# Second attention of a two-layer block: plain fp32 products in place of three products of upper and lower parts

## The chip, the cores and the metric

The program runs on one core of a Trainium2 chip. The metric is the device time of one execution in microseconds. Lower is better.

## What is computed

The reference takes 8 sequences of 256 tokens with 256 features in fp32. Layer 0 normalises them, runs an attention with 32 heads and a mixture of 8 experts, and adds the product of the two. Layer 1 does the same with another attention, of 16 heads with 64 slots each, and 16 experts. The change is in the attention of layer 1. For one sequence (`hs` is 256x256, H = 16, DK = 128, M = 64) it is, cut to what matters:

```python
q = rope(hs @ Wq.T); k = rope(hs @ Wk.T); v = hs @ Wv.T      # per head 256 x 128
s = clip(hs @ Ws1.T @ Ws2.T + bs2, -32, 32)                  # per head 256 x 64
z = cumlogsumexp(s, axis=tokens); es = exp(s); enz = exp(-z)
A = where(mask, q @ k.T * DK ** -0.5, 0)
ok = enz * (A @ es)
qv = softmax(ok)
W2 = where(mask, (qv * enz) @ es.T, 0)
o = W2 @ v
g = hs @ Wg.T
o_g = o * rsqrt(mean(o * o) + EPS) * g_norm_weight * (g * sigmoid(g))
out = o_g @ Wo.T
```

## The kernel before, in words

The stages follow each other: attention 0 (to about 450 us), experts 0 (to about 650 us), attention 1 (to about 1795 us), experts 1 (to the end). Attention 1 is written out engine by engine in `pe_slots`, `act_slots`, `dve_slots` and `pool_slots`. Each engine has its own queue and works it off in order; semaphores (`wait_ge`, `then_inc`) tie them together. There is no planner: the order on each engine is the order of the calls.

The loops: `t` runs over the 8 sequences (turns). Turn 0 has a part "before" and a part "first", the turns 1 to 6 are a hardware loop on TensorE, ACT and DVE, turn 7 is a part "last". On POOL all turns are written out. Within a turn `pp` runs over 8 pairs of heads, with work of three pairs interleaved: of the pair ahead (`ahead`: scores of slots, queries and keys, values and gates, running sum), of this pair (`now`: scores, reading and writing of slots, mixing of values) and of the pair behind (`behind`: normalising and gating of the outputs, turning them, projection). In `pair` of `pe_slots` TensorE's order is: scores of this pair (L1309), slot scores of the next (L1246, L1247), queries and keys of the next even head (L1269), reading of slots (L1295 to L1297), values and gates of the even head (L1282), turning of the outputs of the pair behind (L1344), running sum (L1252, L1255), queries and keys of the odd head (L1269), projection (L1355), turning (L1325), half of the odd head's values and gates (L1282), writing of slots (L1290, L1291), the other half, mixing of values (L1295 to L1297).

The products with weights, the running sum and the projection are made with operands of type fp32r in two parts: the upper part is what a copy to fp32r leaves, the lower part the rest. Three products then make one: upper by upper, upper by lower, lower by upper (`TERMS`). The running sum has constant weights and takes two. The parts are made for every head and every turn:
- tokens: upper on ACT (`next_tokens`, L1424), lower on DVE (`lower_x`, L1560)
- weights of queries and keys: upper on ACT (`upper_qk`, L1442), lower on POOL (`lower_qk`, L1661)
- weights of values and gates: upper on ACT (`upper_vg`, L1455), lower on DVE for odd heads (`lower_vg`, L1542) and on POOL for even ones (`lower_vg`, L1665)
- exponentials: a second exponential on ACT (L1436), lower on POOL (`lower_es`, L1673)
- output weights: upper on ACT with the factor g_half (`upper_wo`, L1449), lower on DVE (`lower_wo`, L1553)
- turned outputs: upper on ACT (L1498), lower on DVE (`lower_og`, L1547)

Around them: ACT copies the queries and keys from PSUM (`copy_qk`, L1459), DVE and POOL make the rotation (L1526 on DVE; L1650 and L1656 on POOL), ACT squares the outputs (L1486), POOL makes the reciprocal of the root mean square from them (`rms`, L1680 to L1685), DVE applies it with the gates (`gated`, L1580), multiplies what was read from the slots (L1602), takes the maximum (L1606), subtracts it (oks, L1609), and masks scores and weights (`keep`, L1538). TensorE may start the queries and keys of a head only when DVE's L1526 has read the bank of the head before. In the turns 1 to 7 POOL also sends rows of tokens to the experts with indirect DMAs (`pool_scatter`, L469): two in each of the pairs 1 to 4, at the end of the pair, and in turn 7 four more in each of the pairs 6 and 7. In turns 0 and 1 DVE has the routing of layer 1 beside its pairs.

Ahead of the stage, `pe_blocks0` calls the part "before", with the queries and keys of head 0, ahead of the last tiles of the router of layer 1 (L853, L861; DVE normalises their tokens in L1067 and copies their logits in L1073). At the end SP loads the expert weights of layer 1 over the weights of the attention as these come free (L2042, L2046).

## Time and profile before

| | us |
|---|---|
| median of 3 runs (2112.66 to 2121.35) | 2117.23 |
| the profiled execution | 2119.67 |
| span of its profile, first to last instruction | 2117.9 |
| TensorE busy in it | 1901.4 (90%) |
| VectorE (DVE) busy | 1418.3 (67%) |
| ScalarE (ACT) busy | 999.4 (47%) |
| GpSimd (POOL) busy | 1010.4 (48%) |

The span is one execution of the program. Busy time is the union of an engine's instructions; the ends of matmuls are modelled, so a busy TensorE (PE) is not TensorE at its peak. PEld is TensorE's weight load. Times in a row are microseconds from the start of the span unless marked ns, and L with a number is the line of the kernel. What stands in square brackets behind a row is the idle time of the engine just ahead of it and what ended it; "issue" is time in which it waited for nothing that the profile shows.

### The profile page before, as it was taken

The page shows a single profiled execution, that of the slowest core. Times are in us where ns is not written, and L with a number is a line of the kernel's source. Part 1 is how long each engine was busy: PE and PEld are TensorE (multiplying, and loading weights), DVE is VectorE, ACT ScalarE, POOL GpSimd, SP SyncE. Part 2 cuts the span into 40 slices and gives each one's busy share as a digit, 9 for nine tenths or more (in the row PEclk, how much of TensorE's full clock was granted, in tenths as well). Part 3 has the DMA queues.
Part 4 walks back from the last instruction along what each step waited for, and adds up shares of the span by engine and source line. Part 5 has one row for each costly group of instructions (what it writes and reads, how often), then busy time and mean ns, then how long its engine had stood idle before and what let it go on. Part 6 is the DMA issues. An engine that isn't in the chain of part 4 may idle for free.

```text
span 2117.9 us, 38348 instructions
## 1 busy us (share of the span) xinstructions
PE 1901.4 (90%) x13358; PEld 1534.4 (72%) x13358; DVE 1418.3 (67%) x2947; ACT 999.4 (47%) x3170; POOL 1010.4 (48%) x1048
## 2 busy tenths in 40 slices
PE   6999999999996988889898898988998987999986
PEld 4767666756565878888888888888888886666654
DVE  5777777743365897777787777877877775333356
ACT  3656554633332544555455454554545543333322
POOL 2000001310164875777777777877787874000056
PEclk9999999999997998999999999999999998999998
DMA  9500000123421000000000000000000223233234
GB/s 349 174 1 2 1 2 16 54 98 95 149 68 63 1 6 1 11 16 2 16 11 11 16 1 16 11 7 16 6 16 11 83 69 117 90 95 94 93 116 129
DMA packets 73643, 112.88 MB, mean 53 GB/s; under 512 B 9248, under 2 KB 63648, under 8 KB 70784
## 3 DMA queue, kind: packets, MB, share of 16 engines
q1 hardware_dynamic: 64112, 84.28, 11.8%
q0 software_dynamic: 9216, 25.18, 3.7%
q8 instruction: 118, 1.93, 0.4%
q10 hardware_dynamic: 144, 1.05, 0.1%
q14 instruction: 53, 0.43, 0.1%
HBM read 62.77 MB, written 47.71 MB: 52 GB/s over the span
## 4 chain that ended last, share of the span: by engine, by line
PE 56%; DVE 18%; POOL 12%; issue 7%; ACT 4%; DMA 2%; POOLq 0%; DVEq 0%; SPq 0%; ACTq 0%
PE ps L1269 6%; PE ps L1355 5%; PE ps L1282 5%; PE ps L1762 4%; PE ps L607 4%; PE ps L591 3%; PE ps L626 3%; DVE work L1580 3%; POOL xg L469 3%; PE ps L1781 2%; PE ps L870 2%; POOL work L1957 2%; PE ps L1290 2%; POOL work L1682 2%; DVE work L1526 2%
## 5 line engine op out<-in xcount | busy, mean ns | idle before, releaser
L1269 PE MATMUL ps<-split 128*128 128x256 f32 x1536 | 224.6, 299 | 84.3 <-DVE work L1526 71.0
L1269 PEld LDWEIGHTS ps<-split 128*128 128x128 f32 x1536 | 206.2, 203 | 91.8 <-issue 77.2
L1282 PE MATMUL ps<-split 128*128 128x256 f32 x1536 | 238.0, 299 | 0.0
L1282 PEld LDWEIGHTS ps<-split 128*128 128x128 f32 x1536 | 201.8, 196 | 7.7
L1650 POOL TENSOR_TENSOR work<-work,rope 128x512 f32<-128x512 f32 x128 | 183.2, 1431 | 33.9 <-ACT work L1459 33.2
L1957 POOL DMA_INDIRECT work<-yg,work x64 | 62.7, 980 | 257.5 <-DMA yg<-work 237.1
L469 POOL DMA_INDIRECT xg<-work x96 | 95.5, 994 | 171.2 <-PE ps L597 155.8
L1661 POOL TENSOR_TENSOR split<-weights,split 128x512 fp32r<-128x512 f32 x128 | 165.6, 1294 | 10.5 <-ACT split L1442 10.5
L1656 POOL TENSOR_TENSOR work<-work 128x512 f32<-128x512 f32 x128 | 164.7, 1287 | 5.1
L710 ACT ACTIVATE work<-ps,work 128x128 f32<-128x128 f32 x256 | 95.5, 373 | 150.3 <-DVE work L809 148.3
L748 DVE COPY work<-ps 128x384 f32<-128x384 f32 x256 | 129.7, 547 | 9.0 <-PE ps L607 8.9
L1538 DVE TENSOR_TENSOR work<-ps,keep_w 128x384 f32<-128x384 f32 x128 | 65.4, 552 | 87.9 <-PE ps L1291 87.9
L712 ACT ACTIVATE work<-ps,work 128x256 f32<-128x256 f32 x256 | 122.4, 478 | 0.0
L1355 PE MATMUL ps<-split 128*128 128x256 f32 x768 | 117.1, 309 | 3.4 <-DVE split L1547 3.4
L1309 PE MATMUL ps<-work 64*128 64x256 f32 (+1 forms) x1024 | 103.5, 343 | 15.2 <-issue 14.0
L1355 PEld LDWEIGHTS ps<-split 128*128 128x128 f32 x768 | 111.3, 219 | 4.2 <-issue 4.2
L1894 DVE SCALAR_TENSOR_TENSOR work<-work,ps 128x176 f32<-128x176 f32 (+1 forms) x95 | 34.9, 368 | 116.1 <-ACT work L1845 116.1
L241 POOL TENSOR_TENSOR work<-work,minus_half 128x2 f32<-128x2 f32 (+1 forms) x13 | 2.6, 203 | 230.3 <-DVE work L228 230.2
L1630 DVE RECIPROCAL work<-ps 128x256 f32<-128x256 f32 x64 | 111.8, 1747 | 0.0
L1580 DVE SCALAR_TENSOR_TENSOR work<-ps,work 128x128 f32<-128x128 f32 x256 | 71.8, 342 | 59.6 <-POOL work L1685 59.5
L607 PE MATMUL ps<-ident,work 128*128 128x128 f32 x768 | 108.0, 276 | 3.6 <-DVE work L748 3.6
L1495 ACT ACTIVATE work<-work 128x256 f32<-128x256 f32 x64 | 26.7, 417 | 176.4 <-DVE work L1609 176.4
(235 smaller groups left out, 5105.2 us busy)
## 6 DMA issues: line engine op xcount, KB each, us to landing
work<-xg SPq DMA_DIRECT2D x118, 128.0 KB, 2.2
yg<-work SPq DMA_DIRECT2D x118, 128.0 KB, 1.7
xg<-work SPq DMA_DIRECT2D x6, 2048.0 KB, 17.4
weights<-in_w SPq DMA_DIRECT2D x8, 1024.0 KB, 9.1
weights<-in_f SPq DMA_DIRECT2D x8, 1024.0 KB, 4.8
weights<-in_f SPq DMA_DIRECT2D x1, 4864.0 KB, 15.3
weights<-in_wo SPq DMA_DIRECT2D x1, 2048.0 KB, 8.3
xn<-work SPq DMA_DIRECT2D x8, 256.0 KB, 2.1
```

Source lines behind the costliest of these rows:

```text
L469: pool.indirect_dma_start(out=rows, out_offset=bass.IndirectOffsetOnAxis(ap=self.index[:, k, c:c + 1], axis=0), in_=src, in_offset=None).t ...
L607: last = pe.transpose(ps[:, 4 + hh, k * P:(k + 1) * P], prob[:, s % RING, hh, k * P:(k + 1) * P], ident[:, :])
L712: act.activation(pr[:, P:BLK], sc[:, 0:SEQ], ACT.Exp, bias=nmax[:, s % RING, 1, hh:hh + 1], accum_out=total[:, bb, 1, h:h + 1]).then_inc(e ...
L748: dve.tensor_copy(probT[:, s % 2, hh, :], ps[:, 4 + hh, 0:BLK]).then_inc(probT_ready.sem, 1)
L1269: last = pe.matmul(ps[:, 2, which * SEQ:(which + 1) * SEQ], w_qk[:, wp, at:at + P], x1_split[:, xp, kc, :], start=n == 0 and kc == 0, stop ...
L1282: last = pe.matmul(ps[:, 3, c * 2 * DK:(c + 1) * 2 * DK], x1_split[:, xp, kc, c * P:(c + 1) * P], w_vg[:, wp, kc * 2 * DK:(kc + 1) * 2 * D ...
L1355: last = pe.matmul(ps[:, 7, c * D:(c + 1) * D], og_split[:, gp, hh, c * P:(c + 1) * P], w_out[:, wp, hh, :], start=h == 0 and c == 0 and n ...
L1580: last = dve.scalar_tensor_tensor(og[:, hh, c, :], ps[:, 6, at:at + P], comb[:, c, hh:hh + 1], gate[:, (2 * pp + hh) % 4, c, :], ALU.mult, ...
L1630: dve.reciprocal(enz[:, n % 2, :, :].rearrange("p c n -> p (c n)"), ps[:, 0, SEQ:2 * SEQ])\
L1650: pool.tensor_tensor(qk[:, h % 4, :, :], raw[:, h % 2, :, :], rope[:, 0, :].unsqueeze(1).broadcast_to([P, 2, SEQ]), ALU.mult).then_inc(rot ...
L1656: pool.tensor_tensor(qk[:, h % 4, :, :], qk[:, h % 4, :, :], rot_s[:, h % 2, :, :], ALU.add)\
L1661: pool.tensor_tensor(w_qk[:, 1, :], w1(h, 0, 2 * KC * DK), w_qk[:, 0, :], ALU.subtract).then_inc(qk_lower.sem, 1)
```

## The change

The operands of type fp32r go, with all that makes them: the three products of `TERMS` become one plain fp32 product of the weights and the tokens themselves, the running sum takes its constant matrix and the exponentials themselves, and the projection takes the turned outputs and the output weights. The factor g_half moves from the output weights to the copy of the turned outputs on ACT. The memory that the parts took is given back. Waits for the parts become waits for what lies behind them: the turned tokens, the loaded weights, the exponentials. SP's loads at the end wait for the products that read the old weights (`vg_done`, `out1_done`) instead of for the lower parts, and `out1_done` now counts every pair.

```diff
@@ running_sum, queries_keys, values_gates, project (TensorE)
-                pe.wait_ge(es_lower.sem, es_lower.at(t, pp + 1))
-                for n in range(2):
-                    pe.matmul(ps[:, 0, SEQ:2 * SEQ], tri_r[:, :], es_split[:, n, :], start=n == 0, stop=False,
-                              skip_group_check=True)
-                for n in range(2):
-                    last = pe.matmul(ps[:, 0, SEQ + P:2 * SEQ], ones_r[:, :], es_split[:, n, 0:P], start=False, stop=n == 1,
-                                     skip_group_check=True)
-                last.then_inc(cum_done.sem, 1)
+                pe.wait_ge(es_ready.sem, es_ready.at(t, pp + 1))
+                pe.matmul(ps[:, 0, SEQ:2 * SEQ], keep_w[:, 0:P], es_both[:, pp % 2, 0:SEQ], start=True, stop=False,
+                          skip_group_check=True)
+                pe.matmul(ps[:, 0, SEQ + P:2 * SEQ], keep_w[:, P:2 * P], es_both[:, pp % 2, 0:P], start=False, stop=True,
+                          skip_group_check=True).then_inc(cum_done.sem, 1)
...
-                    pe.wait_ge(x1_lower.sem, x1_lower.at(t, h // NH1 + 1))
-                pe.wait_ge(qk_lower.sem, qk_lower.at(t, h + 1))
+                    pe.wait_ge(norm1.xT_ready.sem, norm1.xT_ready.at(t, KC * (h // NH1 + 1)))
+                if h % 2 == 0:
+                    pe.wait_ge(w1_loaded[h // 2 % PAIR1], 16)
...
-                    for n, (wp, xp) in enumerate(TERMS):
-                        for kc in range(KC):
-                            at = (which * KC + kc) * P
-                            last = pe.matmul(ps[:, 2, which * SEQ:(which + 1) * SEQ], w_qk[:, wp, at:at + P],
-                                             x1_split[:, xp, kc, :], start=n == 0 and kc == 0,
-                                             stop=n == len(TERMS) - 1 and kc == KC - 1)
+                    for kc in range(KC):
+                        last = pe.matmul(ps[:, 2, which * SEQ:(which + 1) * SEQ], w1(h, (which * KC + kc) * P, P),
+                                         xT[:, kc, :], start=kc == 0, stop=kc == KC - 1)
...
-                    for n, (wp, xp) in enumerate(TERMS):
-                        for kc in range(KC):
-                            last = pe.matmul(ps[:, 3, c * 2 * DK:(c + 1) * 2 * DK], x1_split[:, xp, kc, c * P:(c + 1) * P],
-                                             w_vg[:, wp, kc * 2 * DK:(kc + 1) * 2 * DK], start=n == 0 and kc == 0,
-                                             stop=n == len(TERMS) - 1 and kc == KC - 1)
+                    for kc in range(KC):
+                        last = pe.matmul(ps[:, 3, c * 2 * DK:(c + 1) * 2 * DK], xT[:, kc, c * P:(c + 1) * P],
+                                         w1(h, 2 * KC * DK + kc * 2 * DK, 2 * DK), start=kc == 0, stop=kc == KC - 1)
...
-                        for n, (wp, gp) in enumerate(TERMS):
-
-                            last = pe.matmul(ps[:, 7, c * D:(c + 1) * D], og_split[:, gp, hh, c * P:(c + 1) * P],
-                                             w_out[:, wp, hh, :], start=h == 0 and c == 0 and n == 0,
-                                             stop=h == NH1 - 1 and n == len(TERMS) - 1, skip_group_check=True)
-                if pp == PAIR1 - 1:
-                    last.then_inc(out1_done.sem, 1)
+                        last = pe.matmul(ps[:, 7, c * D:(c + 1) * D], ogT[:, hh, c * P:(c + 1) * P],
+                                         weights[:, W1O + h * D:W1O + (h + 1) * D], start=h == 0 and c == 0,
+                                         stop=h == NH1 - 1, skip_group_check=True)
+                last.then_inc(out1_done.sem, 1)
@@ act_slots (all calls of upper_qk, upper_vg, upper_wo go; next_tokens becomes norm1.act_all)
-                act.activation(es_both[:, pp % 2, :], s_clip, ACT.Exp)
-                act.activation(es_split[:, 0, :], s_clip[:, 0:SEQ], ACT.Exp).then_inc(es_ready.sem, 1)
+                act.activation(es_both[:, pp % 2, :], s_clip, ACT.Exp).then_inc(es_ready.sem, 1)
...
-                    act.copy(og_split[:, 0, :, :].rearrange("p a b -> p (a b)"), ps[:, 1, :]).then_inc(og_upper.sem, 1)
+                    act.activation(ogT.rearrange("p a b -> p (a b)"), ps[:, 1, :], ACT.Copy, scale=g_half[:, 0:1])\
+                       .then_inc(ogT_ready.sem, 1)
@@ dve_slots (all calls of lower_vg, lower_og, lower_wo, lower_x go)
-                    lower_wo(pp - 1)
                     gated(pp - 1)
...
-                if behind:
-                    lower_og(pp - 1)
                 if ahead:
                     gates(2 * n)
-                    lower_vg(2 * n + 1)
                     rotate(2 * n + 1)
@@ pool_slots (all calls of lower_es, lower_qk, lower_vg go)
-                    lower_es(pp + 1)
-                    lower_qk(2 * pp + 3)
                     rotate(2 * pp + 2)
...
-                if further:
-                    lower_qk(2 * pp + 4)
-                    lower_vg(2 * pp + 4)
@@ SP
-                sp.wait_ge(qk_lower.sem, qk_lower.at(SEQ_END, 2 * pp + 2))
-                sp.wait_ge(vg_lower.sem, vg_lower.at(SEQ_END, 2 * pp + 2))
+                sp.wait_ge(vg_done.sem, vg_done.at(SEQ_END, 2 * pp + 2))
...
-                sp.wait_ge(wo_lower.sem, wo_lower.at(SEQ_END, pp + 1))
+                sp.wait_ge(out1_done.sem, out1_done.at(SEQ_END, pp + 1))
```

## Rows read from the trace of the kernel before

**Rows 1.** The page: engines (busy us, share, instructions); chain by engine.

```profile
PE 1901.4 (90%) x13358; PEld 1534.4 (72%) x13358; DVE 1418.3 (67%) x2947; ACT 999.4 (47%) x3170; POOL 1010.4 (48%) x1048
...
PE 56%; DVE 18%; POOL 12%; issue 7%; ACT 4%; DMA 2%; POOLq 0%; DVEq 0%; SPq 0%; ACTq 0%
```

**Rows 2.** Source view of L1247: ns min/median/max, first and last start in us.

```profile
L1247 PE MATMUL ps<-s_split x64: 331/331/523, 680.4 to 1752.3; 96*128 96x256 f32 x64
```

**Rows 3.** Windows: length, busy us PE, PEld, DVE, ACT, POOL, TensorE clock, DMA, GB/s.

```profile
680.45:871.92 191.47, 166.83 (x1280) 156.88 (x1280) 156.81 (x308) 94.80 (x259) 134.07 (x128) 0.91 0.01 3
871.92:1752.30 880.38, 784.59 (x6343) 736.50 (x6342) 664.78 (x1257) 466.33 (x1290) 685.88 (x695) 0.96 0.06 20
...
1094.89:1109.45 14.56, 14.25 (x123) 13.52 (x123) 11.90 (x24) 9.41 (x29) 12.32 (x13) 1.00 0.00 1
```

**Rows 4.** TensorE's waits from 680 to 1753 us: in total, times, longest.

```profile
PE ps L1269 <- DVE work L1526: 70.2, 55, 1.9
PE ps L1344 <- DVE work L1580: 16.0, 28, 1.3
PE ps L1309 <- issue: 14.0, 5, 3.0
PE ps L1295 <- DVE work L1538: 11.7, 7, 3.1
```

**Rows 5.** Timeline of a quick pair: start us, us, engine, line, operation, tiles, shape, count.

```profile
1094.95 1.51 PEld L1269 LDWEIGHTS ps<-split 128*128 128x128 f32 x12
...
1096.39 0.31 PEld L1295 LDWEIGHTS ps<-work 128*128 128x128 f32 x2
...
1099.34 0.51 DVE L1609 TENSOR_TENSOR work<-work 128x256 f32<-128x256 f32 x1
...
1100.59 1.66 PE L1269 MATMUL ps<-split 128*128 128x256 f32 x12 [0.31 <-DVE work L1526]
```

**Rows 6.** Timeline, two streams of plain fp32 products in attention 0.

```profile
28.76 1.89 PE L528 MATMUL ps<-weights,work 128*128 128x256 f32 x8
...
131.20 3.62 PE L652 MATMUL ps<-weights,work 128*128 128x256 f32 x16
```

**Rows 7.** Timeline of a pair without scatters.

```profile
1112.11 0.39 PE L1297 MATMUL ps<-work 128*128 128x64 f32 x2
...
1113.51 1.02 DVE L1609 TENSOR_TENSOR work<-work 128x256 f32<-128x256 f32 x1
...
1115.28 1.67 PE L1269 MATMUL ps<-split 128*128 128x256 f32 x12 [0.45 <-DVE work L1526]
```

**Rows 8.** Timeline of a pair with scatters.

```profile
1160.90 0.96 POOL L469 DMA_INDIRECT xg<-work  x1 [0.30 <-issue]
...
1165.54 1.40 DVE L1609 TENSOR_TENSOR work<-work 128x256 f32<-128x256 f32 x1
...
1167.68 1.67 PE L1269 MATMUL ps<-split 128*128 128x256 f32 x12 [1.90 <-DVE work L1526]
...
1171.42 1.27 POOL L1656 TENSOR_TENSOR work<-work 128x512 f32<-128x512 f32 x1
...
1174.78 1.28 POOL L1665 TENSOR_TENSOR split<-weights,split 128x512 fp32r<-128x512 f32 x1 [0.83 <-ACT split L1455]
...
1175.98 0.37 ACT L1486 ACTIVATE work<-ps,work 128x128 f32<-128x128 f32 x1
```

**Rows 9.** Timeline ahead of the stage.

```profile
664.66 1.37 DVE L1067 TENSOR_SCALAR work<-x_res,work 128x256 f32<-128x256 f32 x1 [0.93 <-POOL work L1125]
...
666.03 2.90 PE L1269 MATMUL ps<-split 128*128 128x256 f32 x12 [11.65 <-POOL split L1661]
...
677.67 0.19 DVE L1073 COPY work<-ps 128x32 f32<-128x32 f32 x1 [0.66 <-PE ps L861]
```

**Rows 10.** Timeline of SP's queue at the end; source view of L1762 (first expert products).

```profile
1761.86 3.25 SPq L2046 DMA_DIRECT2D weights<-in_f  x6
...
L1762 PE MATMUL ps<-weights,work x316: 459/459/558, 1794.9 to 2014.7; 128*128 x158
```

## What the change should do to the time, worked out ahead

> **What bounds the kernel now.** I read the page first, then the stage, then single pairs of heads. The page has TensorE busy for 90% of the span and on 56% of the chain that ended last [rows 1], but that busy share counts modelled ends, so it does not tell whether TensorE sets the pace of the second attention. The stage does. Slot scores of a pair of heads (L1247) are computed 64 times, from 680.45 to 1752.30 us [rows 2, 3]: 63 intervals in 191.47 + 880.38 = 1071.85 us, a mean of 17.0. The quickest steady interval, from 1094.89 to 1109.45, is 14.56 us, of which TensorE is busy for 14.25 [rows 3] and waits for the rest, 0.31 [rows 5]; so 14.25 us is the work that TensorE has in a full pair, and where nothing else holds it, it sets the pace. The other intervals are longer, for two reasons. TensorE waits: 70.2 us in 55 places for the DVE rotation L1526, 16.0 in 28 for the gated outputs L1580, 11.7 in seven for the masked scores L1538, and 14.0 in five for its own loop [rows 4]. And its clock is granted at 0.91 up to 871.92 us and at 0.96 after [rows 3]; between the levels 1.2 and 2.4 GHz that is 18% and 8% of those stretches at the lower one, costing half of 34 us and half of 70 us, so 17 and 35 us.
>
> Who holds TensorE is seen in a pair with scatters [rows 8]. POOL's subtraction L1665, which waits for ACT's upper parts, starts at 1174.78, when its last rotation had ended at 1172.69; behind it on POOL stand two scatters (L469, 0.96 us and 0.30 of issue each), and behind these the rms steps, which DVE's gated outputs and then oks (L1609) and the rotation L1526 wait for. oks moreover takes 1.40 us there, against 0.51 in the quick pair [rows 5, 8]. At the end TensorE stands 1.90 us before the queries and keys of the odd head.
>
> **The plain product.** The code of `values` (L528) makes 4 plain fp32 products of 128x128 by 256 columns per call, and the profile has 8 records for them, in 1.89 us; the 8 products of L652 are 16 records in 3.62 us [rows 6]. So a product is two records, and eight more records take 1.73 us: 0.216 a record, 0.432 a product. A product of parts is one record, three make one product: twelve records from 1094.95 to 1096.39 [rows 5], 0.120 each, 0.360 a product. The plain form is therefore dearer on TensorE by 0.072 a product, although it is one instruction of the program in place of three.
>
> **The change, part by part.**
> (1) TensorE work. A full pair has two groups of queries and keys, two of values and gates and one projection, each four products: 4 x 0.072 = 0.288, five times 1.44 us. The running sum was four records, at 0.12 each 0.48 at most; now it is a plain product of 256 columns, 0.432, and one of 128, estimated at half, 0.216: +0.17. Together +1.61 a pair. 61 full intervals give 98.2, and the two first ones, which have no projection, 1.03 and 1.32: +101 us. All of it lies on the path where TensorE is not waiting.
> (2) The splitting itself: on ACT the copies of upper parts and the second exponential, on DVE the lower parts of values, output weights and outputs, on POOL those of queries, keys, values and exponentials. Taken alone these free engines that TensorE does not wait for as busy engines, so I count them at nothing but through the waits:
> (3) The wait for L1526. With L1665 gone, the scatters follow the last rotation, which ended at 1172.69: two take 2.5 us, to 1175.2, and ACT's last square, which the rms steps need, starts only at 1175.98 [rows 8]. So the rms steps wait for ACT, not for POOL's queue, as they do in pairs without scatters. There [rows 7] the read of slots ends at 1112.11 + 0.39 = 1112.50 and TensorE goes on at 1115.28 after a wait of 0.45: the DVE chain between takes 2.78, with 1.02 for oks, and TensorE's own way 2.33. After the change TensorE's way is 2.33 + 0.29 + 0.17 = 2.79 and the chain 2.78, or 2.27 if oks takes 0.51. oks took more where POOL's L1661 or L1650 ran beside it; L1661 is removed and L1650 then starts earlier, right after the rms steps. So nothing to 0.5 us of slack: the wait falls from 70 to about 2. If oks stays at 1.40, 0.37 is left in each of 55 places, 20 us (the bound used below).
> The Trainium skill, SBUF — State Buffer, Who interferes with whom, says that a VectorE instruction with two SBUF inputs contends with a GpSimd instruction that reads SBUF; by that, the 1.40 turns into 0.51 only where POOL is clear of oks. The pair of 1.40 and 0.51 agrees with it.
> (4) The wait for L1580 (16.0) sits before the turning of outputs, which comes 0.58 later after the rms steps (queries, keys, values and gates are each dearer by 0.29) and whose cause, rms late on POOL, is gone: 0. The wait for L1538 (11.7) is DVE's routing work in the first turns: TensorE comes 0.29 later and DVE's part ahead of it moves with the half group of values by 0.15: 0.44 less in seven places, so 3 less, 9 left. The loop's own 14.0 stays. Together 68 + 16 + 3 = 87 us fewer of waiting.
> (5) The clock. It fell where TensorE had stood still. After 871.92 most of that standing goes: of 35 us some 5 stay, at the five loop turns. Before 871.92 the routing waits stay, and so do the 17. So -30; bounds: 0 if nothing is given back, -52 if all is.
> (6) Small waits between pairs, the first pair's two waits for POOL (L1269 and L1309): 2 less.
> Sum of the stage: 101 - 87 - 30 - 2 = -18.
> (7) Ahead of the stage. The queries and keys of head 0 wait 11.65 us for POOL's lower part, queued behind layer 0's last normalisation; then they take 2.90 at the lower clock (666.03), and only then come the last five router tiles, whose logits DVE has copied at 677.67 [rows 9]. Now this group needs only the turned tokens and runs within the wait. The tiles wait for DVE's last L1067, done at 666.03 by itself. At least the 2.90 leave the path; at most 4.9, with one tile's pass and a shorter L1067. I take 4.5.
> (8) Moved waits. SP's loads of expert weights now wait for vg_done and out1_done, later by up to a pair; queued behind them are only the token loads. The last six loads left at 1761.86, and the first expert product, which needs them, came at 1794.9 [rows 10]: 33 us of cover against one pair, so nothing; were it gone, some 10 us. In the last two pairs the projections are dearer by 0.29 and the lower part of outputs is gone: nothing.
>
> Sum: -18 - 4.5 = -22.5. The profiled execution took 2119.67 us (span 2117.9), 2.4 over the median of the runs, 2117.23. So 2097 for such an execution, and 2095 as a median.
>
> **Rivals.**
> Contention stays: DVE and POOL still meet in oks, and 0.37 to 0.45 are left in 55 places, 20 to 25 us. For: L1650 took its place beside oks already in the scatter pairs. Against: it then starts some 1.5 us before oks. 2095 + 23 = 2118, no change.
> Slower: a plain product costs four of the 0.120 steps, 0.480, in place of 0.432, when groups follow each other with other weights each time. 0.048 x 20 products in 62 pairs is +60: 2155. It decides from 0.45 us a product on (forecast gone at +22). Against: L528 and L652 are such streams, with new weights for every product. The Trainium skill, FP8 and Floating Point Precision, TensorE Precision Notes, has true FP32 as four passes through the array, and by passes alone four stand against three: 2155 too. The measured ratio is 0.432 to 0.360, so the rows speak for 1.2, not 1.33.
> Slower also if the scatters still hold the rms steps: all of (3) to (5) stays, 2095 + 117 = 2212. It needs POOL later by over 0.8 us, plus the 0.58 by which ACT's squares come later.
> More gain: the clock stays up in the first turns and at the loop too (-22): 2073.
>
> **How the numbers follow.** Forecast 0.62, own range 2082 to 2106. Contention 0.17, four steps 0.08, scatters 0.03, more gain 0.10. Over 0.5%, 10.6 us, is about what a measurement of this kernel can tell from no change; below 2106.6 lie nearly all of the forecast and the larger gain: faster 0.70, same 0.19, slower 0.11. The range, 2072 to 2120, takes in the contention and the larger gain and leaves out the slower rivals.
>
> **What would show it.** Per step: (1) groups of 8 records in 1.73 us from first to first, and full pairs of 15.9 us; (3) the wait of TensorE for L1526 near nothing, oks at 0.5, L469 ended before the last square; (4) L1580 not among TensorE's waits; (5) a granted clock near 0.99 after 872 us; (7) slot scores first at about 675 us. Wrong if pairs stay over 16.3 us, or if TensorE's waits name ACT (gates, the turned outputs), whose queue I take to have room.

## The result, and the profile after

| | before | after |
|---|---|---|
| median | 2118.07 us (10 runs, 2112.66 to 2128.72) | 2055.24 us (9 runs, 2049.49 to 2061.04) |
| span of the profiled execution | 2117.9 | 2053.4 |
| slot scores of a pair, first and last start | 680.45, 1752.30 | 671.2, 1690.7 |

The ratio of the times is 0.9701, with an interval of 0.9683 to 0.972: 3.0% faster, 63 us where 22 were forecast. The changed kernel lies below the low end of the range, 2072.

The page of the changed kernel: engines, the queue of TensorE's instructions, the chain by engine. It answers to [rows 1].

```profile
PE 1953.3 (95%) x12078; PEld 1512.7 (74%) x12078; DVE 1208.2 (59%) x2746; ACT 820.3 (40%) x2777; POOL 701.1 (34%) x792
...
q8 instruction: 69, 1.13, 0.2%
...
PE 82%; DVE 6%; POOL 5%; issue 2%; DMA 2%; ACT 2%; POOLq 0%; DVEq 0%; SPq 0%; ACTq 0%
```

TensorE is busy for longer (1953 us against 1901) in a span that is 64.5 us shorter, and the chain runs through it for 82% in place of 56%.

The source view of the slot scores (now L1218), and the windows of the stage, cut behind the same pair as in [rows 3], with one steady pair. They answer to [rows 2, 3].

```profile
L1218 PE MATMUL ps<-s_split x64: 330/333/522, 671.2 to 1690.7; 96*128 96x256 f32 x64
```

```profile
671.15:862.35 191.20, 179.78 (x1072) 153.55 (x1072) 126.46 (x277) 63.28 (x193) 80.20 (x86) 0.94 0.01 4
862.35:1690.60 828.25, 827.36 (x5302) 722.61 (x5301) 493.61 (x1096) 323.64 (x972) 434.32 (x484) 1.00 0.06 19
...
1070.31:1086.04 15.73, 15.73 (x103) 13.78 (x103) 9.04 (x21) 6.73 (x23) 7.21 (x9) 1.00 0.00 0
```

The first stretch, with the routing, is as long as before (191.20 against 191.47). All of the stage's gain lies in the second: 828.25 against 880.38, at a clock of 1.00 in place of 0.96. There TensorE is busy for all but 0.9 us, and a pair takes 15.73; only the last one of a turn, in which TensorE also turns the tokens of the next sequence, takes 17.42.

TensorE's waits in the stage, all that there are. They answer to [rows 4], whose first three lines (the rotation, the gated outputs, its own loop: 100.2 us) have no successor here; the masked scores, L1257 for L1295, are left with 7.7.

```profile
PE ps L1257 <- DVE work L1461: 7.7, 5, 2.7
PE ps L1217 <- DVE s_split L1466: 5.1, 2, 2.7
PE ps L1271 <- POOL work L1547: 1.0, 1, 1.0
```

The timeline of a pair with scatters, in the order of time; it answers to [rows 8].

```profile
1106.14 0.42 DVE L1505 TENSOR_TENSOR work<-work 128x256 f32<-128x256 f32 x1
1106.48 0.68 DVE L1449 TENSOR_TENSOR work<-ps,rope 128x512 f32<-128x512 f32 x1
...
1107.83 1.89 PE L1236 MATMUL ps<-work,weights 128*128 128x256 f32 x8
...
1109.56 1.89 PE L1316 MATMUL ps<-weights,work 128*128 128x256 f32 x8
...
1113.21 1.05 POOL L445 DMA_INDIRECT xg<-work  x1 [0.17 <-issue]
...
1114.57 0.97 POOL L445 DMA_INDIRECT xg<-work  x1 [0.30 <-issue]
...
1117.42 0.20 POOL L1554 TENSOR_TENSOR work<-work,minus_half 128x4 f32<-128x4 f32 x1 [1.89 <-ACT work L1415]
```

oks (L1505) takes 0.42, the rotation ends at 1107.16, and TensorE starts the queries and keys at 1107.83 without a wait: 0.67 us of slack. From there to the projection it is 1.73 us for eight records. The second scatter ends at 1115.54; POOL then waits 1.89 us for ACT's squares.

The head of the stage; it answers to [rows 9]. TensorE now waits for DVE's tokens (L1048 copies the logits, the last of them at 668.41), and the queries and keys of head 0 are done before.

```profile
661.12 0.66 PE L829 MATMUL ps<-ident,work 128*128 128x128 f32 x2 [8.24 <-DVE work L1048]
...
668.41 0.19 DVE L1048 COPY work<-ps 128x32 f32<-128x32 f32 x1 [0.66 <-PE ps L837]
```

Where the 64.5 us of the span went: the stage 52.4 (1071.85 to 1019.45; forecast 18); the head 5.5 (from the last tile's L879, now L855, to the first slot scores 34.7 and 29.2; forecast 4.5); behind the last slot scores 2.8 (365.6 and 362.8; forecast 0); and 3.8 before L855, in code that the change does not touch (645.76 and 641.96). That last part is the difference of two executions, whose TensorE clock in layer 0 differs by 0.01 (0.98 and 0.99). The 2.8 go with the splitting: of all kernels here, the three that do the whole splitting in every turn take 365.6 to 367.2 behind the last slot scores, and the other eight 361.7 to 363.4. So the question is the stage, 34 us beyond the forecast.

### The profile page after: what moved, and what is told of

Its sections match the earlier page's. It is cut to its first block, busy times and chain, and to the rows that moved or that the text cites. A ratio compares the mean times of both kernels' runs of the same rounds, so it can differ in the third digit from the quotient of the medians.

```text
span 2053.4 us, 34683 instructions
## 1 busy us (share of the span) xinstructions
PE 1953.3 (95%) x12078; PEld 1512.7 (74%) x12078; DVE 1208.2 (59%) x2746; ACT 820.3 (40%) x2777; POOL 701.1 (34%) x792
## 4 chain that ended last, share of the span: by engine, by line
PE 82%; DVE 6%; POOL 5%; issue 2%; DMA 2%; ACT 2%; POOLq 0%; DVEq 0%; SPq 0%; ACTq 0%
PE ps L1245 11%; PE ps L1236 10%; PE ps L1316 5%; PE ps L1631 5%; PE ps L1271 4%; PE ps L583 4%; PE ps L567 3%; PE ps L602 3%; PE ps L1259 3%; PE ps L1258 3%; PE ps L1257 3%; PE ps L1650 2%; POOL work L1826 2%; PE ps L846 2%; PE ps L1252 2%
## 5 line engine op out<-in xcount | busy, mean ns | idle before, releaser
L1245 PE MATMUL ps<-weights,work 128*128 128x256 f32 x1024 | 268.6, 396 | 0.0
L1236 PE MATMUL ps<-work,weights 128*128 128x256 f32 x1024 | 244.3, 382 | 0.0
L1245 PEld LDWEIGHTS ps<-weights,work 128*128 128x128 f32 x1024 | 183.5, 194 | 25.6
L1236 PEld LDWEIGHTS ps<-work,weights 128*128 128x128 f32 x1024 | 186.5, 191 | 21.5 <-DVE work L1449 0.8
L686 ACT ACTIVATE work<-ps,work 128x128 f32<-128x128 f32 x256 | 95.2, 372 | 147.5 <-DVE work L785 146.6
L1449 DVE TENSOR_TENSOR work<-ps,rope 128x512 f32<-128x512 f32 x128 | 87.8, 686 | 85.7 <-ACT work L1393 85.7
L1316 PE MATMUL ps<-weights,work 128*128 128x256 f32 x512 | 124.6, 387 | 2.0 <-ACT work L1426 2.0
L1316 PEld LDWEIGHTS ps<-weights,work 128*128 128x128 f32 x512 | 99.3, 194 | 16.7 <-ACT work L1426 2.8
L1398 ACT COPY work<-ps 128x256 f32<-128x256 f32 x128 | 47.1, 368 | 154.7 <-PE ps L1245 154.7
L1631 PE MATMUL ps<-weights,work 128*128 x316 | 106.8, 460 | 0.6 <-ACT work L1708 0.6
L1415 ACT ACTIVATE work<-ps,work 128x128 f32<-128x128 f32 x256 | 90.4, 365 | 42.0 <-PE ps L1259 41.8
L1456 DVE SCALAR_TENSOR_TENSOR work<-work,ps 128x256 f32<-128x256 f32 x128 | 50.7, 396 | 95.6 <-ACT work L1401 95.5
L1393 ACT COPY work<-ps 128x512 f32<-128x512 f32 x128 | 74.8, 584 | 76.7 <-PE ps L1236 76.0
```

Source lines behind the costliest of these rows:

```text
L1236: last = pe.matmul(ps[:, 2, which * SEQ:(which + 1) * SEQ], w1(h, (which * KC + kc) * P, P), xT[:, kc, :], start=kc == 0, stop=kc == KC - 1)
L1245: last = pe.matmul(ps[:, 3, c * 2 * DK:(c + 1) * 2 * DK], xT[:, kc, c * P:(c + 1) * P], w1(h, 2 * KC * DK + kc * 2 * DK, 2 * DK), start=kc ...
L1316: last = pe.matmul(ps[:, 7, c * D:(c + 1) * D], ogT[:, hh, c * P:(c + 1) * P], weights[:, W1O + h * D:W1O + (h + 1) * D], start=h == 0 and ...
L1631: last = pe.matmul(ps[:, 2 + b % 2, 0:GUW], xb4T[:, b % 2, kc * P:(kc + 1) * P], experts1[:, bass.ds(offset[b] + kc * GUW, GUW)], start=kc ...
```

## Experiments

### 1 and 2. Each half of the change alone

The theory (most of the miss is TensorE's stand at its own loop, that is, its idle time at the jump back to the loop's start, which the shorter loop body takes away) and its rivals (the stand hung on other engines, or the chain over DVE sets the pace) were first told apart by a square: TensorE's products of either form, with the splitting and without.

Three products, no splitting:

```diff
@@ ACT
-                act.activation(es_split[:, 0, :], s_clip[:, 0:SEQ], ACT.Exp).then_inc(es_ready.sem, 1)
-                    upper_qk(2 * pp + 3)
-                    upper_vg(2 * pp + 3)
...
@@ DVE
-                    lower_og(pp - 1)
-                    lower_vg(2 * n + 1)
...
@@ POOL
-                    lower_es(pp + 1)
-                    lower_qk(2 * pp + 3)
...
@@ TensorE
-                pe.wait_ge(qk_lower.sem, qk_lower.at(t, h + 1))
+                pe.wait_ge(qk_lower.sem, 1)
...
```

> The kernel before with TensorE's instructions as they were (three products of parts, running sum of four) and the splitting left out: upper and lower parts are made once, of head 0 and turn 0, and all later products use them; the lower parts of the outputs are zero and the parts of the exponentials constant. So everything that is computed from these is of other numbers. ACT, DVE and POOL then have about what they have in the changed kernel, TensorE what it had before. Theory (what was missed in the forecast is mostly TensorE's stand at its own loop, which hangs on the length of TensorE's loop body, 976 weight loads and 976 products a turn before, 816 of each after): the waits for L1526 and L1580 go as they went in the changed kernel, but the stand of 2.5 to 3.0 us at the jump of TensorE's loop stays in all five turns, 14 us, and so do about 49 instruction packets between 870 and 1600 us. Sum: 61 full pairs of 14.25, 23 for the first two, 36 of other waits and low clock that the changed kernel still has, 14 of stand and some 5 of clock behind it: a stage of 947 in place of 1071.85, so 2118 - 125 - 2 = about 1991. Rival 1, the stand hangs on the length of the other engines' loops or on the waits in the pairs: it goes, 1972. Rival 2, without the splitting a pair of 14.25 is too short for the chain over DVE: 0.3 to 0.45 us before L1526 stay in 55 places, about 2010.

Plain products, splitting kept: the kernel before with the products of the changed kernel (here those of queries and keys) behind the old waits.

```diff
                 pe.wait_ge(qk_lower.sem, qk_lower.at(t, h + 1))
...
-                    for n, (wp, xp) in enumerate(TERMS):
...
+                    for kc in range(KC):
+                        last = pe.matmul(ps[:, 2, which * SEQ:(which + 1) * SEQ], w1(h, (which * KC + kc) * P, P),
+                                         xT[:, kc, :], start=kc == 0, stop=kc == KC - 1)
```

> The kernel before with TensorE's plain products of the changed kernel, but all of the splitting still done on ACT, DVE and POOL, and still waited for. The output projection leaves out the factor g_half and reads the upper parts of the turned outputs alone. Theory: TensorE's work is that of the changed kernel, +93 us; the stand at its loop goes with its shorter loop body, -14 and some 5 of clock; the waits for L1526 shrink only by what TensorE comes later, 0.46 in each of 55 places, -25, and those for L1580 by 0.58 in 28 places, -11; with them some 10 of clock. 2118 + 93 - 19 - 25 - 11 - 10 = about 2146. Rival 1: TensorE coming later is enough to take all of the waits away, the splitting itself cost nothing: 2065 or less. Rival 2: the waits move along unshortened: about 2190. The stand at the loop separately: theory none, and about 5 instruction packets in the turns of the loop; rival, 14 us still.

| median, us | splitting done | no splitting |
|---|---|---|
| three products of parts | 2115.49 (before, same chip) | 1989.65 |
| one plain product | 2153.58 | 2055.24 |

The ratios to before are 0.94 [0.9355, 0.9445] and 1.0186 [1.0139, 1.0234]. The splitting costs 126 us beside three products and 98 beside plain ones, though no engine that does it is busy for more than 67%. The plain products by themselves lose: 38 us with the splitting left in, 66 without. The four corners are not alike, though: three have the stand at TensorE's loop (14.0, 13.7 and 12.7 us), the changed kernel has none. With its twin of section 4, which has the stand again (2069.42), the splitting costs 84 us beside plain products, and the plain form loses 80 without the splitting. The change gains because it trades the dearer product for the waits.

Three products without splitting: TensorE's waits, a pair's window, and TensorE's instruction packets from 860 to 1500 us (packets, MB, share).

```profile
PE ps L1310 <- issue: 13.7, 5, 3.1
```

```profile
980.70:994.76 14.06, 14.06 (x124) 13.44 (x123) 9.26 (x21) 5.79 (x18) 9.25 (x11) 1.00 0.06 20
```

```profile
q8 instruction: 49, 0.80, 0.5%
```

The stand at TensorE's loop is all there, 13.7 us, and 1989.65 is near the theory's 1991. In part that is luck: the full pair is 14.06, not 14.25 (more on that below), which is 12 us less in 61 pairs, and the rest of the stage, 948.2 us in all for the theory's 947, is longer by as much.

Plain products with the splitting: TensorE's waits, and its instruction packets from 900 to 1640 us.

```profile
PE ps L1264 <- DVE work L1515: 48.8, 32, 1.6
PE ps L1301 <- issue: 12.7, 5, 2.8
PE ps L1287 <- DVE work L1527: 9.4, 5, 2.8
```

```profile
q8 instruction: 47, 0.77, 0.4%
```

The waits for the rotation shrank as expected (70.2 to 48.8; they are left in the pairs with scatters alone), and the sum came out near, 2154 for 2146. That is luck, since the theory took the stand and its clock, 19 us, away, and the stand stayed: 12.7 us, with a loop body of 1723 instructions against the 1692 of the changed kernel, which has none. So the length of the body was not the whole reason.

### 3. A longer loop in the changed kernel

```diff
                     for kc in range(KC):
+                        for _ in range(12):
+                            pe.wait_ge(s2_lower, 1)
                         last = pe.matmul(ps[:, 2, which * SEQ:(which + 1) * SEQ], w1(h, (which * KC + kc) * P, P),
```

> The changed kernel with 384 more semaphore instructions in a turn of TensorE's loop (12 waits on a long satisfied semaphore ahead of each product of queries and keys, two to an instruction); nothing of the computation is changed. TensorE's loop body is then 816 + 816 + some 60 + 384, longer than that of the kernel before. Theory: the stand at the jump of the loop is back, 2.5 to 3.0 us at the first product of the first pair (the scores) in each of the five turns 2 to 6, and instruction packets flow again, about 45 in the turns of the loop against 5: +14 us, up to 5 more for the clock behind it. What the extra instructions cost by themselves shows in the other pairs, against 15.73 us: nothing where they are hidden behind the products, up to 48 x 0.044 = 2.1 us a pair (the duration of the small instructions on TensorE's load queue in the experts' rows) where they are not. Rival: the stand came from elsewhere (waits for parts, loops of ACT, DVE or POOL); then the first pair of a turn is as long as the others, and the time is 2055 plus what the instructions cost.

2093.25 us, ratio 0.9893 [0.9863, 0.9923]. TensorE's wait at the first scores of a turn, and its packets from 880 to 1620 us:

```profile
PE ps L1273 <- issue: 12.7, 5, 3.0
```

```profile
q8 instruction: 54, 0.88, 0.5%
```

The stand is back in the five turns 2 to 6, and nowhere else. The 48 semaphore instructions themselves cost 0.17 us a pair (15.90 in place of 15.73), but in the first pair of a turn some 1.3 (17.07 to 17.19); no run shows why.

### 4 and 5. The same bodies, shifted

Two kernels whose loop bodies are not touched: the changed kernel, and the one with the splitting kept. Only instructions of TensorE ahead of the stage are added (two waits make one instruction).

```diff
                 slot_rank(0, RANK_BANK)
                 queries_keys(0)
+                for _ in range(128):
+                    pe.wait_ge(s2_lower, 1)
```

> The changed kernel with 64 more semaphore instructions of TensorE ahead of the stage, behind the queries and keys of head 0, where TensorE then stands 8.2 us for the router's tokens anyway. The loop body is the same, 1692 instructions, and nothing of the computation is changed. In the run with the splitting kept, a body of 1723 instructions stood at its jump as before, so the length alone does not decide it. Counted in packets of 16384 bytes (256 instructions of 64) from the start of TensorE's program, the body touches 9 packets in the kernel before (2043 instructions), 9 with three products and no splitting, 8 with the splitting kept and 9 in the long loop, which are just the packets fetched per turn in their traces; in the changed kernel it touches 7 and none is fetched. Shifted by 64 it touches 8. Theory (what counts is how many packets the body touches; 7 stay, 8 do not): the stand at the first scores of a turn is back, five times 2.4 to 3.0 us, with 8 packets a turn, and some 0 to 1.5 of clock behind each: 2055 + 13 + 4 = about 2072. Rival (the length of the body counts, between 1692 and 1723): no stand, 2055.

```diff
                 slot_rank(0, RANK_BANK)
+                for _ in range(2 * 190):
+                    pe.wait_ge(s2_lower, 1)
                 queries_keys(0)
```

> The kernel with TensorE's plain products and the splitting kept, with 190 more semaphore instructions of TensorE ahead of the stage, where it stands 11 us for POOL's lower part. The loop body is the same, 1723 instructions, and touches 7 packets of 256 instructions in place of 8. As there, the projection leaves out g_half and the lower parts of the outputs. Theory (packets touched): the stand at the jump, 12.7 us, goes, with it the lower clock of the pairs behind it, about 5, and hardly a packet is fetched in the loop: 2154 - 18 = about 2136. Rival (length of the body, or the splitting): 2154, the stand as it was.

Shifted: 2069.42 us, ratio 0.9788 [0.9735, 0.9841]. TensorE's wait at the first scores, and its packets from 870 to 1600 us:

```profile
PE ps L1271 <- issue: 13.4, 5, 2.9
```

```profile
q8 instruction: 49, 0.80, 0.5%
```

Behind the same pair as above, the stage takes 846.6 us in place of 828.3, at a clock of 0.99: the stand of 13.4 and 5 more for the clock.

Splitting kept, shifted: 2142.6 us, 11 less than unshifted. The intervals of the two ratios overlap (1.0135 [1.0076, 1.0193] here), so the gain rests on the traces, in which the stand is gone. Its waits for the rotation, the one place where the added instructions stand, and its packets from 880 to 1620 us:

```profile
PE ps L1264 <- DVE work L1517: 48.8, 32, 1.7
PE ps L1264 <- issue: 18.8, 1, 18.8
```

```profile
q8 instruction: 6, 0.10, 0.1%
```

64 instructions that cost nothing where they stand bring the stand of 13.4 us into the changed kernel; 190 take the 12.7 away from the other (and cost 18.8 ahead of the stage, of which some 11 had been waiting anyway, which is why 11 and not 18 were gained). What decides is where the body lies and not its length alone; counted in packets of 256 instructions, it is how many of them the body touches. The count in the expectation of the shifted kernel is not right throughout: the fetches of a turn are 9 also for the bodies of 1723 and of 1692 shifted, and 10 for the long one. The rule that fits all is in the expectation of the last run below.

The Trainium skill, Runtime: NRT & Kernel Launch, Instruction fetch mechanics, has 2048 instructions for TensorE, refilled in blocks of 16 KiB (256 instructions), and a fetch ahead of any taken branch whose target is not in the current window of two pages. The packets of 16384 bytes and the stand behind the jump agree. The sizes do not: 2048 instructions are eight blocks, but bodies of 1692, 1723 and 1789 instructions were fetched again in every turn where they touched eight; and with a window of two pages every body here would be fetched again, but these three were not where they touched seven. The measurement decides.

### 6. POOL beside DVE

```diff
                 if ahead:
+                    if part != "first":
+                        pool.tensor_tensor(pool_extra, rope_lo, rope_hi, ALU.subtract)
                     rotate(2 * pp + 2)
```

> The changed kernel with one subtraction of 128x512 on POOL put back in each pair, where L1661 was: behind the rms steps and ahead of the first rotation. It works on constants and writes a tile that nobody reads; nobody waits for it. It moves POOL's first rotation of a pair about 1.3 us later, so that it lies beside DVE's subtraction of the maximum (oks, 0.42 us in the changed kernel, 1.05 in the median before). Theory 1 (the two contend, which the forecast held for the cause of the 1.40): oks takes 1.0 to 1.4 us again; the slack of 0.63 us between the rotation L1449 and TensorE's next queries and keys is used up, and TensorE waits 0 to 0.4 in each pair: 2055 to 2080. Theory 2 (only POOL's queue counted): oks stays at 0.42 and TensorE waits for nothing, 2055. The Trainium skill, SBUF - State Buffer, Who interferes with whom, would have it as theory 1.

```diff
+                        for n in range(2):
+                            pool.tensor_tensor(pool_extra[:, n, :], rope_lo, rope_hi, ALU.subtract)
```

> The changed kernel with two subtractions of 128x512 on POOL in each pair where there was one in the run before; they work on constants and nobody waits for them. With one, POOL's first rotation still ended 0.33 us ahead of oks, so that nothing lay beside it; where the one subtraction did lie beside a DVE operation of 128x256 with two inputs in the first turns (L385), this took 1.52 us in place of 0.43. With two, POOL's first rotation lies beside oks in every pair. Theory 1 (a DVE operation with two inputs from SBUF stands while POOL's runs): oks takes 1.3 to 1.5 us in place of 0.42, the slack of 0.63 ahead of TensorE's queries and keys is overdrawn by 0.3 to 0.5 in each pair, 62 x 0.4 = 25 us, and the routing of the first turns costs 5 to 10 more: about 2087. Theory 2 (POOL's queue alone): oks 0.42, no wait for the rotation, about 2061 as with one.

One subtraction: 2061.24 us, ratio 0.9745 [0.9701, 0.9788]. It fitted into POOL's gap, its rotation ended before oks, and oks stayed at 0.42; so it told nothing of oks. But in the first turns it met DVE's L385. Source view of that line (ns min/median/max), then the timeline of the meeting:

```profile
L385 DVE TENSOR_TENSOR work<-work x4: 426/1522/1524, 748.7 to 807.9; 128x256 f32<-128x256 f32 x4
```

```profile
748.65 1.26 POOL L1572 TENSOR_TENSOR work<-rope 128x512 f32<-128x512 f32 x1
...
748.67 1.52 DVE L385 TENSOR_TENSOR work<-work 128x256 f32<-128x256 f32 x1
```

Two subtractions: 2071.62 us, ratio 0.9801 [0.9748, 0.9854]. Source view of oks, then POOL's rotation and oks in one pair:

```profile
L1507 DVE TENSOR_TENSOR work<-work x64: 424/1108/1239, 685.4 to 1726.3; 128x256 f32<-128x256 f32 x64
```

```profile
1115.38 1.27 POOL L1543 TENSOR_TENSOR work<-work,rope 128x512 f32<-128x512 f32 x1
...
1115.85 1.08 DVE L1507 TENSOR_TENSOR work<-work 128x256 f32<-128x256 f32 x1
```

oks takes 1.11 in the median in place of 0.42 as soon as POOL's rotation lies beside it: started 0.47 us into POOL's 1.27, it ends 0.28 behind it. That is theory 1. The Trainium skill, SBUF — State Buffer, Who interferes with whom, says the same of a VectorE instruction with two SBUF inputs, and these rows agree. Its price at the end is smaller than expected, at most 0.23 us in a pair (15.96 for 15.73) and not 0.4: most of the 0.66 us fits into the slack.

### 7 and 8. A version that beats both

The square shows what is left: 66 us, if TensorE could have its three products without the splitting. The weights are the same in all turns, and the room that the change gave back holds the lower parts of the queries' and keys' weights of 12 heads.

```diff
@@ POOL, in turn 0
+                        pool.tensor_tensor(w_low[:, h, :], w, w_low[:, h, :], ALU.subtract).then_inc(w_step, 1)
+                        pool.wait_ge(w_step, h + 1)
+                        pool.tensor_tensor(weights_r[:, w1_head(h):w1_head(h) + 2 * KC * DK], w, w_low[:, h, :], ALU.subtract).then_inc(parts_ready, 1)
@@ TensorE, ahead of the stage
+                for _ in range(352):
+                    pe.wait_ge(s2_lower, 1)
@@ TensorE, heads 0 to 11 from turn 1 on
+                        for n, (wp, xp) in enumerate(TERMS):
+                            for kc in range(KC):
+                                at = (which * KC + kc) * P
+                                w = w_low[:, g, at:at + P] if wp else weights_r[:, w1_head(g) + at:w1_head(g) + at + P]
...
```

> A version that is to beat both: the changed kernel, but the weights of queries and keys of 12 of the 16 heads are split once, in turn 0 (upper part by ACT into the room that the change gave back, lower part and the upper part in its place by POOL), and stay; in the turns 1 to 7 their products are again three of parts, 0.360 in place of 0.432 us, with the tokens split once a turn. It makes TensorE's loop body longer, 1789 instructions; 176 semaphore instructions ahead of the stage, where TensorE stands 8.2 us, put its start on an edge, so that it touches 7 packets of 256 instructions and not 8. Theory: 12 heads x 7 turns x 0.26 us (0.29 for the even head's group and 0.23 for the odd one's, as the two traces differ) = 22 us less on TensorE, which sets the pace of every one of these pairs; no stand at the loop; POOL's two subtractions per head lie in turn 0, where they may cost up to 0.7 in six pairs: 2033 to 2038. Rival 1 (the body does not stay): +17, about 2052. Rival 2 (the pairs are no longer set by TensorE, as the splitting's copies and the DVE chain are too long for 15.2 us): less than 10 us gained, 2046 or more.

2080.57 us, ratio 0.9831 [0.9775, 0.9887]: faster than before, slower than the changed kernel. TensorE's waits:

```profile
PE ps L1284 <- DVE work L1497: 19.6, 9, 3.9
...
PE ps L1298 <- issue: 13.9, 5, 3.0
```

Both are costs that the earlier runs had priced: POOL's subtractions beside DVE's routing (19.6 where the changed kernel has 9.0 up to the end of the attention), and the stand. A third lies ahead of the stage. The 176 semaphore instructions that were to place the body do not fit into TensorE's wait there. DVE started its last tokens at 666.76, and TensorE's next product came at 674.21, 7.45 later, where the changed kernel needs 0.61 (660.51 and 661.12):

```profile
674.21 0.66 PE L833 MATMUL ps<-ident,work 128*128 128x128 f32 x2 [15.66 <-issue]
```

That is some 6.8 us more.

```diff
@@ POOL, in turn 1
+                parts(pp, 1)
                 if ahead:
                     rotate(2 * pp + 2)
...
@@ TensorE
-            with pe.Fori(1, SEQ_END) as t:
+            pe_slots(pe, 1, "middle")
+            pe.wait_ge(parts_ready, SPLIT_HEADS)
+            with pe.Fori(2, SEQ_END) as t:
                 pe_slots(pe, t, "middle")
```

> The version with resident parts once more, with what the run before showed. There a full pair with two groups of three products took 15.12 us in place of 15.73, but two things ate it: POOL's 24 subtractions in turn 0 lay beside DVE's routing (the pairs of turn 0 and 1 were 1.6 to 5.3 us longer), and the stand at TensorE's jump was back although the body touched 7 packets by my count from the start of TensorE's program. The fetches of all runs (9 a turn for bodies of 2043, 2044, 1723, 1692 shifted and 1789 instructions, 10 for 2076, none for 1692 and for 1723 shifted by 190) fit one rule only if some 44 to 47 instructions stand ahead of the program's own: then these bodies touch 8, 8, 8, 8, 8, 9, 7 and 7 packets, and those that stood fetched one more than they touch. By that the body of 1789 needs its start at 212 of 256 by the program's count. Here it has it (5 semaphore instructions more in turn 0), and POOL's subtractions are spread over turn 1, behind the routing, in the gaps that the trace shows, with TensorE's turn 1 written out and its loop over the turns 2 to 6. Theory: 6 turns x 6 pairs x 0.61 = 22 us less than the changed kernel, no stand, up to 3 us lost in turn 1: 2033 to 2037. Rival 1 (the rule is not this one): 4 stands of 2.4 to 3.0 and clock, 2045 to 2050. Rival 2 (POOL's subtractions in turn 1 again hold DVE or the rms steps): more than 5 us lost in turn 1, 2038 and more.

2030.46 us (2028.5 to 2035.85, 5 runs), ratio 0.9572 [0.9553, 0.959], against 0.9701 of the change. A pair with two such groups, and TensorE's waits with no "issue" among them at the loop:

```profile
1083.12:1098.24 15.12, 15.12 (x112) 13.59 (x111) 9.26 (x21) 6.36 (x19) 7.27 (x9) 1.00 0.00 0
```

```profile
PE ps L1290 <- DVE work L1501: 9.1, 7, 2.7
PE ps L1232 <- DVE s_split L1506: 5.1, 2, 2.7
```

Nothing was lost in turn 1, and the body of 1789 instructions stayed, with its start put where the rule says. Behind the first eleven pairs the stage takes 806.5 us in place of 828.3; these 22 us are the theory's. The rest of the 25, some 5 us, lies in the first pairs, at a clock of 0.97 in place of 0.94; the shifted kernel, with the changed kernel's code there, has 0.97 too, so these 5 are not the version's own.

## Why the prediction was off, step by step

(1) The price of the plain product held: eight records in 1.73 us, and a full pair without splitting goes from 14.06 (three products) to 15.73, +1.67 where 1.61 was forecast. The base was off. I took 14.56 less the 0.31 that the profile shows as a wait, 14.25, for TensorE's work. It is 14.06. In the pair of [rows 5] the running sum's last two records started at 1099.94 and the queries and keys at 1100.59, 0.65 later. Without a wait the same step takes 0.18, as the kernel with three products and no splitting shows. The line of the kernel before, then two of that one:

```profile
1099.94 0.34 PE L1255 MATMUL ps<-split,ones_r 128*128 128x128 f32 x2
```

```profile
999.79 0.34 PE L1255 MATMUL ps<-split,ones_r 128*128 128x128 f32 x2
999.97 1.65 PE L1270 MATMUL ps<-split 128*128 128x256 f32 x12
```

So the wait was 0.47 and not 0.31: 0.16 of it lay under the modelled end of the product before. In 55 places that is 9 us of waiting which I had counted as work that stays.

(3) and (4), the waits for the rotation and the gated outputs: 86 us gone where 84 were forecast, and the two reasons given are in the rows (the scatters end before the last square, oks takes 0.42). Their shares differ. Section 2 shows that 21 of the 70 us go because TensorE comes later, and the other 49 only with the splitting. POOL beside oks lengthens oks, as section 6 shows, but with it back in nearly every pair no product of TensorE waits for the rotation and a pair costs at most 0.23 more, so its own share is small. The rival of contention, 20 to 25 us, did not come: what it needs, POOL beside oks, is what the change takes away. Nor is 0.51 an oks clear of POOL, as (3) has it: that one, at 1099.34, began within POOL's L1661, and a clear one takes 0.42. The masked scores lost 4.0 for a forecast of 3.

The step that failed is the sentence "The loop's own 14.0 stays" in (4), and with it the 5 us of low clock at the loop turns in (5). The change shortens TensorE's loop body from 2043 to 1692 instructions, and the body then stays where it is at the jump. In the kernel before, from 870 to 1600 us, and in the changed one, from 857 to 1595, the instruction packets of TensorE's queue are these, one line of each kernel:

```profile
q8 instruction: 49, 0.80, 0.5%
```

```profile
q8 instruction: 5, 0.08, 0.0%
```

I had read "issue" as a fixed cost of the loop. It was a row with a cause, and the page had the queue beside it. Sections 3 to 5 and the last run show that cause; they also show that the changed kernel has its 14 us by a narrow margin, as the same body shifted by 64 instructions loses them, with the 5 of clock. The loop is not the whole miss: with the stand back the changed kernel takes 2069.42, still below the low end of the range. The rest are the smaller terms of (1), (5), (7) and (8).

(5) The clock gave back some 40 us and not 30. The first stretch stands at 0.94 and the second at 1.00; by the reading of the prediction 11 and 0 us are left of 17 and 35. In the second stretch TensorE hardly stood still any more, at the loop turns neither.

(7) The head gave 5.5 for 4.5, above its bound of 4.9: besides the group, DVE's last normalisation ended 1.3 us earlier after the last tile. Most of that is its own time, 0.41 us in place of the 1.37 of [rows 9], where POOL's L1661 ran beside it; the rest fits the lower parts of the tokens, 0.66 us of DVE's queue that are gone. One line before, one after:

```profile
664.60 1.28 POOL L1661 TENSOR_TENSOR split<-weights,split 128x512 fp32r<-128x512 f32 x1
```

```profile
660.51 0.41 DVE L1042 TENSOR_SCALAR work<-x_res,work 128x256 f32<-128x256 f32 x1 [0.93 <-POOL work L1099]
```

(8) "Nothing" in the last pairs was 2.8 of gain.

Together, beyond the forecast of the stage, 34 us: the loop 14, the hidden part of the waits 9 less 4 for the dearer product, smaller waits some 5, the clock some 10, of which 5 belong to the loop's turns. The loop with its clock and the hidden wait are shown by runs; the other 5 of clock are read from rows, not tried by themselves. Of the rivals, "more gain" (2073) had the right sign with only the clock in it. Neither the four-step product (a group would take 1.92 us, and took 1.73) nor the scatters came true.

The range was made of the costs that I had doubts about. The loop was not among them: I had given it one value and no bounds.

## What to carry to other kernels

A wait in the profile starts at the modelled end of the instruction before. Take the true one from starts: the step from one start to the next, less the same step where nothing waits. And an "issue" at the top of a hardware loop is to be compared with the instruction queue: a change that shortens or moves the loop body can take it away or bring it.

Splitting fp32 into parts saved 0.072 us a product on TensorE and cost 126 us beside it, in waits and in the clock behind them, on engines that were busy for 47 to 67% of the time. If the operand doesn't change between turns, split it once, and away from other engines' two-input work: this gave another 25 us, 22 of them by the products.

## What the runs showed of the hardware that I had not expected

In these nine kernels TensorE's loop body costs nothing at its jump where it touches seven packets of 256 instructions, and 2.4 to 3.1 us a turn, with nine or ten packets fetched, where it touches eight or nine. Where the body starts counts as much as its length.

| kernel | body, instructions | start, in 256 | blocks touched | stand at the jump, us |
|---|---|---|---|---|
| before | 2043 | 212 | 8 | 14.0 |
| three products, no splitting | 2044 | 213 | 8 | 13.7 |
| plain, splitting kept | 1723 | 84 | 8 | 12.7 |
| the same, shifted by 190 | 1723 | 18 | 7 | none |
| after | 1692 | 48 | 7 | none |
| after, shifted by 64 | 1692 | 112 | 8 | 13.4 |
| after, long loop | 2076 | 16 | 9 | 12.7 |
| parts split in turn 0 | 1789 | 1 | 8 | 13.9 |
| parts split in turn 1 | 1789 | 212 | 7 | none |

Bodies and starts are counted in the built programs, the start as what is left over by 256. The blocks follow if 44 to 47 instructions stand ahead of the program's own, which is fitted and not seen: with 45, the changed kernel's body lies from 93 to 1784 and touches seven blocks. No other number of blocks, with any number of instructions ahead, sorts the nine into those with a stand and those without; the two shifted kernels were forecast by an earlier count with none ahead, which failed for the parts split in turn 0; the last row is the only one that this rule forecast.

A semaphore instruction on TensorE whose condition has long been met costs 0.1 us where many stand in a row (18.8 us for 190), and little between products (0.17 us for 48, but 1.3 in the first pair of a turn).

A DVE operation with two SBUF inputs that starts together with POOL's 128x512 subtraction takes 1.52 us in place of 0.43: it ends about 0.28 us behind POOL's end, whenever it began within it. So did every oks that began within a POOL operation on two tiles, 63 of 64 in the kernel before and 59 of 64 in the one with two subtractions, by 0.28 to 0.29 us; the others took 0.42 to 0.43.
